# Cross-attention with a routed FFN on one core: value matmuls at the end of the next step, slots worked two to three pairs apart, and maximum matmuls that no one reads in the last two groups

## The chip, the cores and the metric
The kernel is written in Bass and runs on one core of one Trainium2 chip. The metric is the device time of one launch in microseconds (us). The engines are PE (matmuls), DVE (vector), ACT (activations), POOL (GpSimd) and SP (which issues most DMAs); each works through its own list of instructions in the order written, and they meet only at semaphores (`wait_ge`, `then_inc`).

## The reference
`x` and `ctx` are 8 batches of 512 rows of 256 numbers. What is computed, cut to what matters:

```
xn  = layernorm(x)
q, k, v = xn Wq' + bq, ctx Wk' + bk, ctx Wv' + bv        # 16 heads of 16
z   = softmax(q k') v                                     # per head, over 512 keys
x1  = x + layernorm(z + xn) * gamma + beta
n   = layernorm(x1);  e = argmax over 8 experts of n gate_w'
out = x1 + n + n expert_w[e]'
```

## The kernel before, in words
**Stages.** First q, k and v of the 8 batches are computed (about the first 115 us) and written to scratch in DRAM. Then come 32 groups `G` of four heads, four groups to a batch; then a short piece in which the rows are counted per expert and a table is made; then the slot stage: the rows, sorted by expert into DRAM, are read back in 40 blocks of 128 rows, worked in 20 pairs `q` and written to their places.

**A group.** Loop `G` has four steps `kt` (128 keys each). In a step, PE issues, in this order: `shifted(G, kt, 0)` (score matmul of head 0, into one of three banks), `score_unit(G + 2, 2kt)` (a pair of maximum matmuls, the scores of the group two ahead, only for their row maxima), in step 2 `gates(G - 3)` (expert scores of 128 rows of an earlier group), in step 3 of every fourth group `ranks_of`, then `shifted` 1 and 2, `attend` of the step before (value matmuls, all into bank 6), the second `score_unit`, `shifted` 3, and in step 0 `transpose_x1(G - 3)`. ACT takes the exponential of each score bank (`exponent`, L774); in step 0 it also copies bank 6 of the group before (`take_zT`, L764) and the x1 transposes (`take_xT`, L780). DVE reduces each pair of maximum matmuls (`row_maxima`, L872) and between these eight `unit`s does small work: z's transposes and reciprocal (`token_major`, units 3, 4 and 5), statistics, the gate scores (`take_scores`, unit 4) and, in the groups where a batch ends, the argmax and places of its rows (`find_best` to `destination`).

**What sets the order.** A score matmul may write its bank when the exponential (or `take_xT`) of three entries before has read it (`free_bank`; `st_order` lists the entries). The maximum matmuls, `gates` and `ranks_of` share two double banks in turn, in the order of `mx_order`: entry n waits until entries up to n - 2 have been read by DVE:

```
pe.wait_ge(max_done, n - 1)                       # score_unit, n = mx_at["mx", G, unit]
pe.wait_ge(max_done, mx_at["gt", T] - 1)          # gates
```

`attend(4G)`, the first of a group, waits until `take_zT(G - 1)` has emptied bank 6. The last two groups have no `score_unit`.

**The slot stage.** Per pair `q`: SP loads two blocks (`load_row`, into a ring of RP blocks; a slot is free again after `keep_sum` and `row_targets`); DVE takes mean and variance (`row_bn`, `row_aggr`), ACT the square root (`take_std`), DVE the scales (`row_scales`), ACT the normalized rows (`normalize`, L806); PE transposes them (`transpose_rows`, L1416); ACT writes the high part (`high_xfT`, L822), DVE the low part (`low_xfT`, L1177); PE multiplies by the expert's matrix (`mix`, 12 matmuls at L1210, after two `value_load`s that read the expert from the table); ACT makes x1 + n (`keep_sum`, L814) and DVE adds it (`finish`, L1187); POOL scatters the two blocks to the output (`store_rows`, L674). The orders are written out: PE issues transposes(q+1), mix(q); ACT high(q), keep_sum(q), std(q+2), normalize(q+1); DVE low(q), statistics(q+2), targets(q), finish(q), scales(q+2).

Of the kernel before, what the change touches and what calls it, by code (L numbers as in the profile page):

```python
# [25 lines left out]
P = 128  # L26
# [4 lines left out]
ALU = mybir.AluOpType  # L31
# [11 lines left out]
def xattn_ffn_kernel(nc: bass.Bass, x, ctxT, WqT, bq, WkT, bk, WvT, bv, gamma, beta, gateT, expertT, identity_in, upper_in, out):  # L43
# [19 lines left out]
    XR, RR, RP = 4, 6, 8  # L63
# [4 lines left out]
    for G in range(GALL):  # L68
        for kt in range(TT):
            st_order += [("st", G, kt, h) for h in range(HG)]  # L70
            if G >= 3 and kt == 0:
                st_order.append(("xt", G - 3))
            if G + 2 < GALL:
                mx_order.append(("mx", G + 2, 2 * kt))
            if G >= 3 and kt == 2:
                mx_order.append(("gt", G - 3))
            if G >= 7 and G % 4 == 3 and kt == 3:
                mx_order.append(("ps", (G - 7) // 4))
            if G + 2 < GALL:
                mx_order.append(("mx", G + 2, 2 * kt + 1))  # L80
# [5 lines left out]
    with ExitStack() as ctx:  # L86
# [128 lines left out]
        row_in = [k_free[:, i * RW:(i + 1) * RW] for i in range(RP)]  # L215
        at = RP * RW
        basis = [k_free[:, at + 2 * i * D:at + 2 * (i + 1) * D].rearrange("p (j d) -> p j d", j=2) for i in range(2)]
        at += 4 * D
# [4 lines left out]
        rs4 = work[:, 7204:7216].rearrange("p (i w j) -> p i w j", i=2, w=3)  # L223
# [460 lines left out]
        def _(act):  # L684
# [115 lines left out]
            def normalize(q):  # L800
                i = q % 2
                act.wait_ge(row_scale, 2 * (q + 1))
                if q >= 2:
                    act.wait_ge(xfT_ready, q - 1)
                for j in range(2):
                    nc.scalar.activation(xf[i][:, j, :], row_in[(2 * q + j) % RP][:, 0:D], ACT.Identity,  # L806
                                         scale=rs4[:, i, 0, j:j + 1], bias=rs4[:, i, 1, j:j + 1]).then_inc(xf_done, 1)

            def keep_sum(q):
                i = q % 2  # L810
                if q >= 2:
                    act.wait_ge(result_done, q - 1)
                for j in range(2):
                    nc.scalar.activation(basis[i][:, j, :], row_in[(2 * q + j) % RP][:, 0:D], ACT.Identity,  # L814
                                         scale=rs4[:, i, 2, j:j + 1], bias=rs4[:, i, 1, j:j + 1]).then_inc(basis_done, 1)
# [20 lines left out]
        def _(dve):  # L836
# [196 lines left out]
            for G in range(GALL):  # L1033
                batch_ends = G >= 6 and G % 4 == 2
                batch_next = G >= 7 and G % 4 == 3
                b = (G - 6) // 4
                for unit in range(2 * HG):
                    if G + 2 < GALL:
                        row_maxima(G + 2, G % 2, unit)
                    if unit == 0 and 1 <= G < GALL - 1:  # L1040
                        transpose_max(G + 1, (G + 1) % 2)
                    if unit == 0 and batch_next:
                        find_first(b)
                    if unit == 0 and G >= 8 and G % 4 == 0:
                        destination((G - 8) // 4)
                    if unit == 1 and G >= 2:
                        y_bn(G - 2)
                    if unit == 1 and batch_next:
                        pick(b)
# [8 lines left out]
                    if unit == 5 and batch_ends:  # L1058
                        find_best(b)
                    if unit == 6 and batch_ends:  # L1060
                        find_equal(b)
                    if unit == 6 and batch_next:
                        place(b)
                    if unit == 7 and batch_ends:
                        rank_ties(b)
                    if unit == 7 and batch_next:
                        own_place(b)
# [94 lines left out]
            def row_scales(q):  # L1162
                i = q % 2
                dve.wait_ge(row_std, q + 1)
                if q >= 2:
                    dve.wait_ge(basis_done, 2 * (q - 1))
                nc.vector.reciprocal(rs4[:, i, 0, :], std4[:, i, :]).then_inc(row_rstd, 1)
                dve.wait_ge(row_rstd, q + 1)
                nc.vector.scalar_tensor_tensor(rs4[:, i, 1, :], mv4[:, i, :, 0], -1.0, rs4[:, i, 0, :], ALU.mult, ALU.mult).then_inc(row_scale, 1)
# [35 lines left out]
        @block.tensor  # L1205
        def _(pe):
# [173 lines left out]

            for unit in range(2 * HG):
                score_unit(1, 1, unit)

            for G in range(GALL):
                for kt in range(TT):
# [3 lines left out]
                    if G >= 3 and kt == 2:  # L1389
                        gates(G - 3)  # L1390
                    if G >= 7 and G % 4 == 3 and kt == 3:
                        ranks_of((G - 7) // 4)
                    shifted(G, kt, 1)
                    shifted(G, kt, 2)
                    if TT * G + kt >= 1:
                        attend(TT * G + kt - 1)
                    if G + 2 < GALL:
                        score_unit(G + 2, (G + 2) % NG, 2 * kt + 1)
                    shifted(G, kt, 3)
                    if G >= 3 and kt == 0:  # L1400
                        transpose_x1(G - 3)
            attend(TT * GALL - 1)
# [73 lines left out]
```

## Time and profile before

| | |
|---|---|
| Time, median of 3 runs | 749.67 us (743.21 to 752.16) |
| Profiled execution: its own time / span of its instructions | 748.38 us / 746.6 us |
| Busy in the span | PE 75%, DVE 66%, ACT 55%, POOL 40% |
| Mean granted clock of PE | 0.831 (1.0 is 2.4 GHz, 0.5 is 1.2 GHz) |
| Chain that ended last | PE 64%, ACT 13%, issue 10%, DVE 8%, DMA 2% |

The profile is of one execution. A matmul's record reaches from its start to the modelled end of its results, so two matmuls that follow each other overlap in the records; spaces are therefore taken from start to start. "PEclk" is the clock that the chip granted to PE. A time in brackets is what the engine stood idle before an instruction, with the instruction that let it go as far as the profile can tell; where an instruction waits for several semaphores that name can be wrong. The chain of waits is followed back from the last instruction.

### The profile page before, as it was taken

Reading aid. Unit: us, or ns where it says so; the run is one execution under the profiler, and the core shown is the slowest. Engines: PE = TensorE matmul, PEld = TensorE weight load, DVE = VectorE, ACT = ScalarE, POOL = GpSimd, SP = SyncE. Lnnn points to the kernel's source line nnn. Section 1 sums busy time; section 2 is a strip of 40 time slices with the busy share of each in tenths; the row PEclk is TensorE's granted clock in tenths of the full one; section 3 lists DMA queues with packets and bytes.
Section 4 is the critical chain, followed back from the end, with each engine's and each line's share of the span. In section 5 each row is a group of like instructions: output and inputs, shape, how many; then the busy total and the mean of one; then the engine's idle time right before and its main releaser. Section 6 shows DMA issues by size and latency. Waiting matters only on the chain.

```text
span 746.6 us, 10547 instructions
## 1 busy us (share of the span) xinstructions
PE 562.8 (75%) x3052; PEld 298.7 (40%) x3052; DVE 494.3 (66%) x995; ACT 413.3 (55%) x805; POOL 296.4 (40%) x513
## 2 busy tenths in 40 slices
PE   5999879988988888888888888888931544454453
PEld 4888633333333333333333333333221433344342
DVE  6888787988888888888888888886152233223321
ACT  5566526766667667667677667677513333333340
POOL 7222130443346345445456666646350222222222
PEclk8999957999999999999999999999555555555555
DMA  7899751324323224225324223221013111211100
GB/s 240 295 331 323 262 146 54 103 56 119 92 62 101 76 61 118 60 60 195 96 65 119 61 76 103 60 74 35 1 42 85 58 51 51 76 56 54 51 32 15
DMA packets 62598, 74.92 MB, mean 100 GB/s; under 512 B 21966, under 2 KB 37710, under 8 KB 62288
## 3 DMA queue, kind: packets, MB, share of 16 engines
q1 hardware_dynamic: 59088, 65.86, 30.2%
q0 software_dynamic: 3456, 8.41, 3.1%
q8 instruction: 25, 0.41, 0.2%
q14 instruction: 29, 0.24, 0.1%
HBM read 46.95 MB, written 28.33 MB: 101 GB/s over the span
## 4 chain that ended last, share of the span: by engine, by line
PE 64%; ACT 13%; issue 10%; DVE 8%; DMA 2%; SPq 1%; POOL 1%; ACTq 0%; POOLq 0%; DVEq 0%
PE ps L1350 18%; PE ps L1210 14%; PE ps L1335 14%; PE ps L1230 8%; ACT work L774 6%; DVE row_max L872 3%; PE ps L1416 3%; ACT work L806 3%; PE ps L1366 2%; ACT zT L764 2%; DVE work L1139 2%; PE ps L1256 2%; PE ps L1273 1%; ACT work L780 1%; DMA sh_scr<-shift_parts 1%
## 5 line engine op out<-in xcount | busy, mean ns | idle before, releaser
L872 DVE TENSOR_REDUCE row_max<-ps 128x2 f32<-128x1024 f32 x256 | 307.1, 1211 | 72.1 <-PE ps L1230 71.6
L774 ACT ACTIVATE work<-ps 128x512 f32<-128x512 f32 x512 | 272.3, 604 | 135.4 <-PE ps L1335 135.3
L1335 PE MATMUL ps<-q_op,k_op 50*128 50x512 f32 x512 | 173.2, 465 | 20.1 <-ACT work L774 10.7
L1350 PE MATMUL ps<-work,v_aug 128*32 128x512 f32 x1024 | 149.3, 658 | 0.8 <-ACT work L774 0.7
L1230 PE MATMUL ps<-k_op,q_op 48*128 48x512 f32 x512 | 133.8, 487 | 5.3 <-DVE row_max L872 5.3
L1335 PEld LDWEIGHTS ps<-q_op,k_op 50*128 50x128 f32 x512 | 75.7, 198 | 79.8 <-ACT work L774 44.0
L1230 PEld LDWEIGHTS ps<-k_op,q_op 48*128 48x128 f32 x512 | 54.9, 198 | 124.8 <-DVE row_max L872 56.2
L674 POOL DMA_INDIRECT out<-q_free,work x40 | 39.4, 985 | 138.8 <-DVE q_free L1187 132.7
L1416 PE MATMUL ps<-identity,work 128*128 128x128 f32 x80 | 22.3, 434 | 90.2 <-ACT work L806 90.2
L1187 DVE TENSOR_TENSOR q_free<-ps,k_free 128x512 f32<-128x512 f32 x20 | 13.8, 692 | 112.4 <-PE ps L1210 112.4
L798 ACT ACTIVATE work<-work,eps 128x2 f32<-128x2 f32 x20 | 5.9, 295 | 91.2 <-DVE work L1148 91.2
L1416 PEld LDWEIGHTS ps<-identity,work 128*128 128x128 f32 x80 | 14.3, 217 | 95.8 <-ACT work L806 79.1
L956 DVE STREAM_TRANSPOSE zt<-zT 128x256 f32<-128x256 f32 x64 | 38.5, 606 | 15.1 <-ACT zT L764 15.1
L549 POOL TENSOR_TENSOR shift_parts<-maxT,shift_parts 128x32 fp32r<-128x32 f32 x32 | 8.2, 256 | 99.8 <-ACT shift_parts L709 99.6
L594 POOL TENSOR_TENSOR z_sb<-zt,recip 128x256 f32<-128x256 f32 x32 | 19.9, 623 | 65.8 <-DVE recip L959 65.8
L1210 PE MATMUL ps<-experts_hi,xfT_hi 128*128 x80 | 36.4, 455 | 9.7 <-issue 8.4
L1366 PE MATMUL ps<-gate_mid,work 128*128 128x8 f32 x128 | 20.4, 268 | 26.8 <-ACT work L774 25.4
L634 POOL DMA_INDIRECT sorted_scr<-rows,work x32 | 32.4, 1011 | 10.1 <-issue 8.6
L545 POOL TENSOR_TENSOR experts_hi<-work,experts_hi 128x1024 fp32r<-128x1024 f32 x7 | 16.9, 2409 | 44.0 <-ACT experts_hi L715 44.0
L1350 PEld LDWEIGHTS ps<-work,v_aug 128*32 128x32 f32 x1024 | 20.8, 111 | 33.7 <-issue 17.6
L1366 PEld LDWEIGHTS ps<-gate_mid,work 128*128 128x128 f32 x128 | 18.3, 206 | 39.8 <-ACT work L774 36.5
L1210 PE MATMUL ps<-experts_hi,xfT_lo 128*128 x80 | 33.1, 414 | 0.0
(157 smaller groups left out, 869.4 us busy)
## 6 DMA issues: line engine op xcount, KB each, us to landing
op_scr<-parts SPq DMA_DIRECT2D x32, 512.0 KB, 4.0
q_op<-op_scr SPq DMA_DIRECT2D x64, 128.0 KB, 2.7
k_op<-op_scr SPq DMA_DIRECT2D x64, 128.0 KB, 2.9
k_free<-sorted_scr SPq DMA_DIRECT2D x40, 128.5 KB, 2.1
work<-in_ctxT SPq DMA_DIRECT2D x8, 512.0 KB, 5.7
work<-in_x SPq DMA_DIRECT2D x8, 512.0 KB, 6.0
q_op<-op_scr SPq DMA_DIRECT2D x64, 64.0 KB, 2.5
k_op<-op_scr SPq DMA_DIRECT2D x64, 64.0 KB, 2.8
```

The lines of the kernel that those rows point to most:

```text
L634: nc.gpsimd.indirect_dma_start(sorted_scr, bass.IndirectOffsetOnAxis(ap=dest[:, b % 2, t:t + 1], axis=0), rows[:, TT * b + t, :], None).th ...
L674: nc.gpsimd.indirect_dma_start(out_rows, bass.IndirectOffsetOnAxis(ap=out_at[:, i % RR:i % RR + 1], axis=0), results[i % RR], None, bounds ...
L774: nc.scalar.activation(probs[:, s % STEPS, h, :], st_bank("st", G, kt, h), ACT.Exp).then_inc(exp_done, 1)
L806: nc.scalar.activation(xf[i][:, j, :], row_in[(2 * q + j) % RP][:, 0:D], ACT.Identity, scale=rs4[:, i, 0, j:j + 1], bias=rs4[:, i, 1, j:j ...
L872: nc.vector.reduce_max(row_max[:, i, unit:unit + PAIRS * TT + 1:PAIRS * TT], mx_bank("mx", G, unit), AX_X).then_inc(max_done, 1)
L956: nc.vector.transpose(zt[:, i, half, :], zT[:, i, :].rearrange("p (a c) -> p c a", c=DH)[:, half]).then_inc(zt_done, 1)
L1210: ins = nc.tensor.matmul(dst, l, r, start=(n == 0), stop=(n == len(pairs) - 1))
L1230: ins = nc.tensor.matmul(bank[:, par, :], q_op[rows_of, pair, qt * P:(qt + 1) * P], k_op[rows_of, pair, :], start=True, stop=True)
L1335: nc.tensor.matmul(bank, k_op[rows_of, pair, kt * P:(kt + 1) * P], q_op[rows_of, pair, :], start=True, stop=True).then_inc(st_ready, 1)
L1350: ins = nc.tensor.matmul(ps[2 * DH * h:2 * DH * (h + 1), ZT_BANK, :], v_aug[:, G % 2, kt, h, :], probs[:, s % STEPS, h, :], start=(kt == 0 ...
L1366: ins = nc.tensor.matmul(mx_bank("gt", T)[:, 0, 0:E], xT[:, T % 2, c, :], gate_mid[:, c, :], start=(c == 0), stop=(c == KC - 1))
L1416: ins = nc.tensor.transpose(ps[:, XFT_BANKS[i], at:at + P], xf[i][:, j, c * P:(c + 1) * P], identity[:, :])
```

## The change
In the loop, PE issues `attend` of the step before as the last thing of a step, `gates` in step 3 after `ranks_of`; ACT runs `take_zT` in step 1 after the exponential of head 1. DVE's small work moves to later units to match. In the last two groups PE issues pairs of maximum matmuls (`stay_active`) into banks that hold nothing then; no one reads them. In the slot stage the orders are written further apart, the ring of loaded blocks has 12 places instead of 8, the scales four instead of two, and `basis` lies elsewhere.

```diff
-    XR, RR, RP = 4, 6, 8
+    XR, RR, RP = 4, 6, 12
 # mx_order, per step kt
-            if G >= 3 and kt == 2:
-                mx_order.append(("gt", G - 3))
             if G >= 7 and G % 4 == 3 and kt == 3:
                 mx_order.append(("ps", (G - 7) // 4))
+            if G >= 3 and kt == 3:
+                mx_order.append(("gt", G - 3))
...
 # ACT, loop
                         exponent(G, kt, h)
...
-                    if kt == 0 and G >= 1:
-                        take_zT(G - 1)
+                        if kt == 1 and h == 1 and G >= 1:
+                            take_zT(G - 1)
 # ACT, slots
-            take_std(0)
-            take_std(1)
+            for q in range(3):
+                take_std(q)
             normalize(0)
+            normalize(1)
+            high_xfT(0)
             for q in range(PQ):
-                high_xfT(q)
+                if q + 1 < PQ:
+                    high_xfT(q + 1)
+                if q + 2 < PQ:
+                    normalize(q + 2)
+                if q + 3 < PQ:
+                    take_std(q + 3)
                 keep_sum(q)
-                if q + 2 < PQ:
-                    take_std(q + 2)
-                if q + 1 < PQ:
-                    normalize(q + 1)
 # DVE, loop: after the maximum of each unit
-                    if unit in (3, 4) and G >= 1:
-                        token_major(G - 1, unit - 3)
-                    if unit == 4 and G >= 3:
-                        take_scores(G - 3)
-                    if unit == 5 and G >= 1:
-                        token_major(G - 1, 2)
...
+                    if unit in (4, 5) and G >= 1:
+                        token_major(G - 1, unit - 4)
                     if unit == 6 and batch_next:
                         place(b)
+                    if unit == 6 and G >= 3:
+                        take_scores(G - 3)
+                    if unit == 6 and G >= 1:
+                        token_major(G - 1, 2)
...
 # DVE, slots
-            for q in range(2):
                 row_scales(q)
+            row_bn(2)
+            row_aggr(2)
+            row_scales(2)
+            low_xfT(0)
             for q in range(PQ):
-                low_xfT(q)
-                if q + 2 < PQ:
-                    row_bn(q + 2)
-                    row_aggr(q + 2)
-                row_targets(q)
-                finish(q)
-                if q + 2 < PQ:
-                    row_scales(q + 2)
+                if q + 1 < PQ:
+                    low_xfT(q + 1)
+                if q + 3 < PQ:
+                    row_bn(q + 3)
+                    row_aggr(q + 3)
+                if q >= 1:
+                    row_targets(q - 1)
+                    finish(q - 1)
+                if q + 3 < PQ:
+                    row_scales(q + 3)
+            row_targets(PQ - 1)
+            finish(PQ - 1)
 # PE, loop
+            def stay_active(G, unit):
+
+                pe.wait_ge(max_done, mx_at["mx", GALL - 1, 2 * HG - 1] + 1)
+                for par in (1, 0):
+                    rows_of = slice(HALF * par, HALF * par + ROWS)
+                    pair, qt = PAIRS * (G % NG) + unit // TT, unit % TT
+                    nc.tensor.matmul(ps[:, 3 + 2 * par, :], q_op[rows_of, pair, qt * P:(qt + 1) * P], k_op[rows_of, pair, :],
+                                     start=True, stop=True)
...
                     shifted(G, kt, 0)
                     if G + 2 < GALL:
                         score_unit(G + 2, (G + 2) % NG, 2 * kt)
-                    if G >= 3 and kt == 2:
-                        gates(G - 3)
+                    else:
+                        stay_active(G, 2 * kt)
                     if G >= 7 and G % 4 == 3 and kt == 3:
                         ranks_of((G - 7) // 4)
+                    if G >= 3 and kt == 3:
+                        gates(G - 3)
                     shifted(G, kt, 1)
                     shifted(G, kt, 2)
-                    if TT * G + kt >= 1:
-                        attend(TT * G + kt - 1)
                     if G + 2 < GALL:
                         score_unit(G + 2, (G + 2) % NG, 2 * kt + 1)
+                    else:
+                        stay_active(G, 2 * kt + 1)
                     shifted(G, kt, 3)
                     if G >= 3 and kt == 0:
                         transpose_x1(G - 3)
+                    if TT * G + kt >= 1:
+                        attend(TT * G + kt - 1)
 # PE, slots
             transpose_rows(0)
+            transpose_rows(1)
             for q in range(PQ):
-                if q + 1 < PQ:
-                    transpose_rows(q + 1)
                 mix(q)
+                if q + 2 < PQ:
+                    transpose_rows(q + 2)
```

## Rows read from the trace of the kernel before

**Rows 1.** Windows: us, busy of each engine, PEclk (granted clock), DMA share, GB/s.
```profile
302.80:306.20 3.40, 3.40 (x17) 1.36 (x15) 1.81 (x4) 1.36 (x3) 1.05 (x2) 0.50 0.14 41
...
527.00:543.00 16.00, 15.31 (x60) 4.93 (x56) 2.45 (x11) 7.76 (x15) 4.72 (x9) 0.50 0.00 1
660.00:747.00 87.00, 39.26 (x156) 32.81 (x156) 21.65 (x87) 24.53 (x51) 19.91 (x21) 0.58 0.13 42
```

**Rows 2.** Timeline of PE over three groups: start, us, line, op; x1 transposes.
```profile
297.01 0.44 PE L1359 MATMUL ps<-identity,rows 128*128 128x128 f32 x2
...
311.50 0.44 PE L1359 MATMUL ps<-identity,rows 128*128 128x128 f32 x2
...
325.35 0.44 PE L1359 MATMUL ps<-identity,rows 128*128 128x128 f32 x2
```

**Rows 3.** Timeline of one group, all engines; in brackets the idle time before.
```profile
500.61 1.07 PE L1350 MATMUL ps<-work,v_aug 128*32 128x512 f32 x8
...
502.26 0.44 PE L1359 MATMUL ps<-identity,rows 128*128 128x128 f32 x2
...
502.86 0.59 ACT L764 ACTIVATE zT<-ps 128x512 f32<-128x512 f32 x1
...
504.21 1.06 PE L1350 MATMUL ps<-work,v_aug 128*32 128x512 f32 x8
...
505.20 0.50 PE L1230 MATMUL ps<-k_op,q_op 48*128 48x512 f32 x2
...
505.74 1.23 DVE L872 TENSOR_REDUCE row_max<-ps 128x2 f32<-128x1024 f32 x1 [0.81 <-PE ps L1230]
...
506.88 0.60 DVE L956 STREAM_TRANSPOSE zt<-zT 128x256 f32<-128x256 f32 x1
...
507.11 0.58 PE L1366 MATMUL ps<-gate_mid,work 128*128 128x8 f32 x4 [0.94 <-ACT work L774]
507.40 1.19 DVE L872 TENSOR_REDUCE row_max<-ps 128x2 f32<-128x1024 f32 x1
...
508.06 1.07 PE L1350 MATMUL ps<-work,v_aug 128*32 128x512 f32 x8
...
510.90 1.06 PE L1350 MATMUL ps<-work,v_aug 128*32 128x512 f32 x8
```

**Rows 4.** Timeline of the slot stage, from one mix to the next.
```profile
703.96 0.58 PE L1210 MATMUL ps<-experts_hi,xfT_hi 128*128 x1 [0.47 <-issue]
...
706.93 0.69 DVE L1187 TENSOR_TENSOR q_free<-ps,k_free 128x512 f32<-128x512 f32 x1 [5.87 <-PE ps L1210]
...
707.87 0.68 DVE L1177 TENSOR_TENSOR xfT_lo<-ps,xfT_hi 128x512 fp32r<-128x512 f32 x1
...
709.54 0.29 ACT L798 ACTIVATE work<-work,eps 128x2 f32<-128x2 f32 x1 [4.43 <-DVE work L1148]
...
709.70 0.99 POOL L674 DMA_INDIRECT out<-q_free,work  x1 [0.30 <-issue]
709.74 1.08 ACT L806 ACTIVATE work<-k_free,work 128x256 f32<-128x256 f32 x2
...
710.87 1.11 PE L1416 MATMUL ps<-identity,work 128*128 128x128 f32 x4 [3.98 <-ACT work L806]
712.02 0.60 ACT L822 ACTIVATE xfT_hi<-ps 128x512 fp32r<-128x512 f32 x1 [1.20 <-PE ps L1416]
...
712.37 0.58 PE L1210 MATMUL ps<-experts_hi,xfT_hi 128*128 x1 [0.39 <-issue]
```

**Rows 5.** Chain of waits, first and last mix: start us, us, what.
```profile
577.89 2.92 PE ps L1210 x12
...
732.15 2.94 PE ps L1210 x12
```

**Rows 6.** Timeline of PE in the last group: its first and last value matmuls.
```profile
525.13 1.93 PE L1350 MATMUL ps<-work,v_aug 128*32 128x512 f32 x8
...
541.63 1.94 PE L1350 MATMUL ps<-work,v_aug 128*32 128x512 f32 x8 [0.69 <-ACT work L774]
```

More of the change, by code:

```diff
@@ L215, in xattn_ffn_kernel @@
         row_in = [k_free[:, i * RW:(i + 1) * RW] for i in range(RP)]
+        basis = [work[:, 3072 + 2 * i * D:3072 + 2 * (i + 1) * D].rearrange("p (j d) -> p j d", j=2) for i in range(2)]
         at = RP * RW
-        basis = [k_free[:, at + 2 * i * D:at + 2 * (i + 1) * D].rearrange("p (j d) -> p j d", j=2) for i in range(2)]
-        at += 4 * D
         xf = [work[:, 6144 + 2 * i * D:6144 + 2 * (i + 1) * D].rearrange("p (j d) -> p j d", j=2) for i in range(2)]
@@ L222, in xattn_ffn_kernel @@
         std4 = work[:, 7200:7204].rearrange("p (i j) -> p i j", i=2)
-        rs4 = work[:, 7204:7216].rearrange("p (i w j) -> p i w j", i=2, w=3)
+        rs4 = work[:, 7204:7228].rearrange("p (i w j) -> p i w j", i=4, w=3)
         counts, blocks, ends, ends_all, grow, grow2, total2 = [k_free[:, at + E * i:at + E * (i + 1)] for i in range(7)]
@@ L805, in normalize @@
                 for j in range(2):
-                    nc.scalar.activation(xf[i][:, j, :], row_in[(2 * q + j) % RP][:, 0:D], ACT.Identity,
-                                         scale=rs4[:, i, 0, j:j + 1], bias=rs4[:, i, 1, j:j + 1]).then_inc(xf_done, 1)
+                    nc.scalar.activation(xf[q % 2][:, j, :], row_in[(2 * q + j) % RP][:, 0:D], ACT.Identity,
+                                         scale=rs4[:, q % 4, 0, j:j + 1], bias=rs4[:, q % 4, 1, j:j + 1]).then_inc(xf_done, 1)
             def keep_sum(q):
-                i = q % 2
                 if q >= 2:
@@ L813, in keep_sum @@
                 for j in range(2):
-                    nc.scalar.activation(basis[i][:, j, :], row_in[(2 * q + j) % RP][:, 0:D], ACT.Identity,
-                                         scale=rs4[:, i, 2, j:j + 1], bias=rs4[:, i, 1, j:j + 1]).then_inc(basis_done, 1)
+                    nc.scalar.activation(basis[q % 2][:, j, :], row_in[(2 * q + j) % RP][:, 0:D], ACT.Identity,
+                                         scale=rs4[:, q % 4, 2, j:j + 1], bias=rs4[:, q % 4, 1, j:j + 1]).then_inc(basis_done, 1)
             def high_xfT(q):
@@ L1048, in _ @@
                     if unit == 1 and batch_next:
-                        pick(b)
+                        rank_ties(b)
                     if unit == 2 and G >= 2:
                         y_aggr(G - 2)
-                    if unit in (3, 4) and G >= 1:
-                        token_major(G - 1, unit - 3)
-                    if unit == 4 and G >= 3:
-                        take_scores(G - 3)
-                    if unit == 5 and G >= 1:
-                        token_major(G - 1, 2)
[L1058 to L1061, printed above, removed]
+                    if unit == 2 and batch_next:
+                        find_first(b)
+                    if unit == 3 and batch_next:
+                        pick(b)
+                    if unit in (4, 5) and G >= 1:
+                        token_major(G - 1, unit - 4)
                     if unit == 6 and batch_next:
                         place(b)
+                    if unit == 6 and G >= 3:
+                        take_scores(G - 3)
+                    if unit == 6 and G >= 1:
+                        token_major(G - 1, 2)
                     if unit == 7 and batch_ends:
-                        rank_ties(b)
+                        find_best(b)
                     if unit == 7 and batch_next:
@@ L1162, in row_scales @@
             def row_scales(q):
-                i = q % 2
+                i = q % 4
                 dve.wait_ge(row_std, q + 1)
-                if q >= 2:
-                    dve.wait_ge(basis_done, 2 * (q - 1))
-                nc.vector.reciprocal(rs4[:, i, 0, :], std4[:, i, :]).then_inc(row_rstd, 1)
+                if q >= 4:
+                    dve.wait_ge(basis_done, 2 * (q - 3))
+                nc.vector.reciprocal(rs4[:, i, 0, :], std4[:, q % 2, :]).then_inc(row_rstd, 1)
                 dve.wait_ge(row_rstd, q + 1)
-                nc.vector.scalar_tensor_tensor(rs4[:, i, 1, :], mv4[:, i, :, 0], -1.0, rs4[:, i, 0, :], ALU.mult, ALU.mult).then_inc(row_scale, 1)
+                nc.vector.scalar_tensor_tensor(rs4[:, i, 1, :], mv4[:, q % 2, :, 0], -1.0, rs4[:, i, 0, :], ALU.mult, ALU.mult).then_inc(row_scale, 1)
                 nc.vector.tensor_scalar(rs4[:, i, 2, :], rs4[:, i, 0, :], 1.0, None, ALU.add).then_inc(row_scale, 1)
```

3 lines of the change are left out of this document (1 added, 2 removed).

## The prediction

> **What bounds the kernel now.** I read the granted clock by windows first, then the order of PE's work in the loop over groups, then one pair of slots at the end. [rows 1] split the span: in the last of the 32 attention groups PE is busy 15.31 of 16.00 us at a granted clock of 0.50 (the 1.2 GHz level), and the last 87 us show PE busy 39.26, DVE 21.65, ACT 24.53 us: no engine is half used there, so a chain of waits sets that end. [rows 2] are the x1 transposes, one per group: the spaces are 14.49 us for a group in which the clock drops, at 302.80 [rows 1], and 13.85 for one with `ranks_of`.
>
> [rows 3] show one plain group, without either. Its value matmuls (`attend`, L1350) start at 500.61, 504.21, 508.06, 510.90: steps of 3.60, 3.85, 2.84, and a fourth of 2.84 makes 13.13, the plain group. The 3.60 step waits for ACT, which puts `take_zT` (0.59) ahead of `take_xT`, and the third score matmul needs that bank. The 3.85 step waits for DVE: the maximum that starts at 505.74 must end before `gates` at 507.11, so 1.37 from its start. After that it is 0.95 to the next value matmuls.
>
> [rows 4] show one pair in the slot stage: mix at 703.96, its sum (`finish`) at 706.93, then low part 707.87, statistics, `take_std` 709.54, `normalize` 709.74, transposes 710.87, high part 712.02, next mix 712.37. All of it is one chain of 8.41 us, because `normalize(q+1)` stands behind `take_std(q+2)` on ACT, and that behind `finish(q)` on DVE. From the first mix to the last [rows 5] it is 732.15 - 577.87 = 154.28 us for 19 intervals.
>
> **The slot stage.** Nothing is added but a longer prefetch. PE now issues mix(q), then transposes(q+2); ACT issues high(q+1), normalize(q+2), std(q+3), keep_sum(q); DVE finishes q-1. So mix(q) finds both halves ready. What remains are two rings. PE's: transposes to mix 1.50 (710.87 to 712.37, the two `value_load`s included), mix to its end 2.97 (703.96 to 706.93): 4.47, in series [rows 4]. ACT and DVE's: high 0.60, low to std 1.67 (707.87 to 709.54), std to the next on ACT 0.20 (709.54 to 709.74), keep_sum, taken as `normalize`'s 1.08: about 3.5. `normalize` falls into ACT's wait for the statistics. In the rows a mix runs at the low clock (the mean of the stage is 0.58 [rows 1]); as PE would rest under a fifth of the time, I expect the 2.4 GHz level for part of the stage, where PE's ring is below ACT's 3.5. I take 3.9 between 3.5 and 4.47, nearer the ring that the clock doesn't touch. Then 18 x 3.9 + 2.97 (the last mix has no transposes ahead of it) = 73.2, a gain of **81.1**; the bounds are 88.3 and 70.9. The other queues hold: POOL's two indirect stores per pair take 0.99 each with 0.30 ahead of it [rows 4], 2.6 a pair; SP loads 12 rows ahead instead of 8, a load waits for `keep_sum` and `row_targets` of six pairs before, and with targets now one pair later that leaves over an iteration. `row_targets(q-1)` and `finish(q-1)` also wait for stores of three pairs earlier; these were issued over two iterations before. I leave the first mix where it is (it now stands behind a third pair's statistics, but no longer behind the chain).
>
> Here a page can be held against a row. The row has 1.50 us between transposes and mix, and I count it whole. The Trainium skill, page "TensorE: Matmul & The Clock Gate", section "Architectural detail: the array is 16× 32×32, not 1× 128×128", gives PE a queue of 64 entries; if the `value_load`s run ahead while older matmuls drain, only the transposes' own 1.1 us would stay, PE's ring would be about 4.1 at the low clock, and by an estimate from it the sum 3 us shorter. No row separates the two.
>
> **The loop.** attend moves behind the fourth score matmul; `gates` moves from the third step to the fourth; zT is taken in the second step. Laid out with [rows 3]:
> - First step: 3.60 less zT's 0.59: 3.0.
> - Plain step: value matmuls to next 0.99 (504.21 to 505.20), then eight score matmuls whose waits are now covered by the 0.99: 2.5 (at least 2.4 if nothing waits, at most the 2.84 of before).
> - Second step: attend(4G) now waits for zT, which stands between ACT's second and third exponential: 2.5 + 0.59 = 3.1.
> - Third and fourth together hang on DVE. From the second step's attend: 0.99, an estimated 0.12 for the score matmul ahead, and 0.54 (505.20 to 505.74) to the fifth maximum, 1.14 + 0.52 for it and the first z transpose (505.74, 506.88, 507.40), the same again for the sixth maximum and the second transpose, then the seventh maximum: its reader, the eighth pair of maximum matmuls, may start only 1.37 later, since `gates` has taken the bank between them. Then about 0.7 to attend (estimated under the 0.95 from gates to attend, as gates' own part is gone). Together 1.65 + 3.32 + 1.37 + 0.7 = 7.0.
>
> The new group is 3.0 + 3.1 + 7.0 = 13.1: the waits removed (zT, and `gates` on the fourth maximum) come back as `gates` waiting on the sixth and the eighth maximum pair on the seventh. With ranks ahead of gates, gates itself waits for the seventh maximum, and gates to attend (0.95, with the eighth pair in it some 1.2) follows: 7.5, and the batch's small steps on DVE bring it to 7.9, so 14.0 instead of 13.85. So 21 plain groups give about -1 and six with ranks +1: **nothing**. If the layout is off by 0.3 a group either way, 27 groups give 8 us.
>
> The clock in the loop: it is 0.50 for 302.80 to 306.20 [rows 1], one group in four, 14.49 - 13.13 = 1.36 us each, seven such spaces in all [rows 2]. It begins 5.79 after the x1 transposes (297.01), just where the value matmuls after gates begin (502.26 to 508.06 in the undisturbed group, 5.80): behind a stretch of 2.86 us (504.21 + 0.99 to 508.06) with only score matmuls and the small gates in it. That stretch becomes about 3.5 in the fourth step, so I expect more drops: 12, for **+6.8**; bounds none (-9.5) and all 27 (+27).
>
> **The last two groups.** The added maximum matmuls (32 of them) write banks that no one reads then and wait only for the last maximum. At full clock a step leaves ACT's four exponentials as the longer work, so they cost nothing as long as the clock holds; if it doesn't they cost PE time. What they may save: from 525.13 to 541.63 [rows 6] lie five value groups at the low clock, 1.93 instead of 1.06 [rows 3]: 4.4, and about 1 more on scores and transposes; against it `token_major`'s last step now stands behind `place` and the scores, some 0.5. I take **-5**, bounds +3 and -7.
>
> Sum: 746.6 - 81.1 + 0 + 6.8 - 5 = 667 us span; the profiled run took 748.4, 1.8 more than its span, so 669; the last digit is not known, and I say **668**. The profiled run stands 1.3 under the median of the runs shown.
>
> **The rivals.**
> - The clock drops in every group (0.18): +20 on my sum, **688**. For it: the stretch without value matmuls grows to 3.5 and both new waits lie in it. Against: the next group opens with a dense step, and today's drops end after one. The Trainium skill, same page, section "A second HAM failure mode: psum-queue depth-cycling", says that matmul groups that cycle through PSUM banks with small idles between them make the clock swing between its levels; by it this would be the case, and the rows agree so far that one group in four does it.
> - The loop is freed (0.08): no new wait on DVE shows, the fourth step is 2.5 + 0.95. Then a group is 12.0, 27 x 1.1 = 30 off, no added drops: **632**. Against it: two banks and the order of the maxima.
> - The slot stage is held by its transfers (0.07): row loads or stores come late, 5.5 a pair, 18 x 1.6 = 29 more: **697**. Against it: the loads go out six pairs ahead, the stores have three pairs to land.
> - **Slower** (0.03): the clock falls in the fourth step and stays at 0.50, as it did in the last group [rows 1]. A group then takes the last group's 16.5 (525.13 to 541.63) plus eight maximum pairs at some 0.4: 19.7, +6.6 in 27 groups, 178 in all, **840**. It outweighs the slot stage's 81 from 13 groups on. Against it: with maximum matmuls beside the score matmuls, today's drops were over after 3.4 us.
> - The slot stage doesn't change (0.02), as another wait of equal length takes over: 668 + 81, **749**, no change.
>
> **The numbers.** Forecast 0.62, within 650 to 685; with the rivals' chances as given, the range of 645 to 692 leaves out the freed loop, the late transfers and the slow cases. A measurement of this kernel can tell 2% (15 us) from no change. Faster than 734: 0.62 + 0.18 + 0.08 + 0.07 = 0.95; same 0.02; slower 0.03.
>
> **What would show it.** In the slot stage: mix to mix 3.5 to 4.5 instead of 8.41, ACT and PE both busy over half, `finish` no longer waiting for PE. In the loop: x1 transposes still 13 us apart, `gates` and the eighth maximum pair waiting for DVE, attend(4G) for zT, the wait of the third score matmul for `take_xT` gone. Clock at 1.00 through the last group. It is wrong if mix to mix stays above 5.5, if the groups leave 12.7 to 13.5 without a drop of the clock, or if more than half of them show the drop.

## The result and the profile after

The changed kernel takes **691.19 us** (median of 3 runs, 688.57 to 692.98), before 749.67: ratio 0.9233 [0.9129, 0.9336]. It is faster, by 58 us where 82 were forecast. The profiled execution has a span of 689.4 us (before 746.6) at a mean granted clock of 0.86 (before 0.831).

The difference of the two spans, cut at the same events in both traces:

| stretch | before | after | measured | forecast |
|---|---|---|---|---|
| start to the x1 transposes of group 3 | 147.15 | 142.80 | -4.35 | 0 |
| from there to those of group 29 (26 spaces) | 355.11 | 392.79 | **+37.7** | +6.8 |
| from there to z of the last group (POOL) | 43.47 | 43.41 | 0 | -5 |
| from there to the first mix | 32.14 | 30.88 | -1.3 | 0 |
| first mix to last mix | 154.28 | 64.59 | **-89.7** | -81.1 |
| last mix to the end | 14.45 | 14.92 | +0.5 | 0 |

The sum is -57.2, which is 746.6 - 689.4.

Windows of the kernel after (columns as in [rows 1]): the loop from group 3 to group 29, two pieces of one of its groups, and the slot stage.
```profile
142.80:535.60 392.80, 348.77 (x1852) 144.78 (x1851) 296.56 (x471) 245.34 (x495) 180.18 (x324) 0.84 0.29 79
360.20:363.60 3.40, 2.44 (x19) 1.07 (x11) 3.40 (x7) 1.78 (x5) 1.25 (x2) 1.00 0.02 3
363.60:370.40 6.80, 6.80 (x29) 2.50 (x29) 3.99 (x6) 3.69 (x9) 1.60 (x3) 0.50 0.84 308
...
612.80:672.00 59.20, 39.91 (x276) 32.49 (x275) 43.39 (x180) 47.15 (x104) 31.86 (x33) 1.00 0.40 124
```
The same stretch of the kernel before:
```profile
147.20:502.30 355.10, 309.44 (x1852) 126.06 (x1851) 296.82 (x471) 244.18 (x494) 179.82 (x325) 0.97 0.32 88
```
The whole loop runs at 0.84, before at 0.97. DVE and ACT do nearly the same work in both (DVE 296.56 us here and 296.82 before, ACT 245.34 and 244.18), so nothing was added to them: 37.7 us were added in which PE ran slower or stood. The slot stage has the clock at 1.00, where [rows 1] had a mean of 0.58 at the end.

Timeline of the kernel after, one undisturbed group (all engines; it answers to [rows 3]):
```profile
156.11 0.41 PE L1366 MATMUL ps<-identity,rows 128*128 128x128 f32 x2
...
156.45 1.07 PE L1357 MATMUL ps<-work,v_aug 128*32 128x512 f32 x8
...
158.95 0.60 ACT L763 ACTIVATE zT<-ps 128x512 f32<-128x512 f32 x1
...
159.66 1.06 PE L1357 MATMUL ps<-work,v_aug 128*32 128x512 f32 x8 [0.53 <-issue]
...
162.27 1.07 PE L1357 MATMUL ps<-work,v_aug 128*32 128x512 f32 x8
...
163.10 1.18 DVE L872 TENSOR_REDUCE row_max<-ps 128x2 f32<-128x1024 f32 x1
...
164.43 0.58 PE L1373 MATMUL ps<-gate_mid,work 128*128 128x8 f32 x4 [0.43 <-ACT work L773]
164.73 1.17 DVE L872 TENSOR_REDUCE row_max<-ps 128x2 f32<-128x1024 f32 x1
165.96 0.50 PE L1237 MATMUL ps<-k_op,q_op 48*128 48x512 f32 x2 [0.52 <-DVE row_max L872]
...
166.62 1.07 PE L1357 MATMUL ps<-work,v_aug 128*32 128x512 f32 x8
...
169.39 0.41 PE L1366 MATMUL ps<-identity,rows 128*128 128x128 f32 x2
```
Steps of 3.21, 2.61 and 4.35 from value matmuls to value matmuls, and 13.28 from x1 transposes to x1 transposes. All three new waits are there: the value matmuls at 159.66 for zT (158.95), gates at 164.43 for the sixth maximum (the profile names ACT, whose exponential was long done; the maximum that began at 163.10 ends just before), the eighth pair at 165.96 for the seventh maximum.

The same, PE only, of a group in which the clock falls:
```profile
353.68 0.41 PE L1366 MATMUL ps<-identity,rows 128*128 128x128 f32 x2
...
359.83 1.06 PE L1357 MATMUL ps<-work,v_aug 128*32 128x512 f32 x8
...
362.00 0.58 PE L1373 MATMUL ps<-gate_mid,work 128*128 128x8 f32 x4 [0.44 <-ACT work L773]
...
363.53 0.74 PE L1237 MATMUL ps<-k_op,q_op 48*128 48x512 f32 x2 [0.52 <-DVE row_max L872]
...
364.62 1.93 PE L1357 MATMUL ps<-work,v_aug 128*32 128x512 f32 x8
...
368.69 0.69 PE L1366 MATMUL ps<-identity,rows 128*128 128x128 f32 x2
```
It takes 15.01. From 359.83 to 364.62 there are no value matmuls, the clock is 0.50 from 363.60 (the windows above), and the value matmuls at 364.62 last 1.93 instead of 1.06. In this loop the clock falls 16 times, each time between 9.8 and 12.2 us behind the x1 transposes: in or right behind the fourth step. All six groups with ranks are touched by it; there gates waits longer, 1.34 for the seventh maximum. The clock is low for 122.9 us in all, before for 23.9 us in seven times.

Timeline of the kernel after in the slot stage, one pair (all engines; it answers to [rows 4]):
```profile
640.08 1.07 ACT L811 ACTIVATE work<-k_free,work 128x256 f32<-128x256 f32 x2
...
640.80 0.38 PE L1217 MATMUL ps<-experts_hi,xfT_hi 128*128 x1 [0.93 <-issue]
...
641.06 0.57 ACT L819 ACTIVATE xfT_hi<-ps 128x512 fp32r<-128x512 f32 x1
...
641.67 0.69 DVE L1177 TENSOR_TENSOR xfT_lo<-ps,xfT_hi 128x512 fp32r<-128x512 f32 x1 [0.40 <-ACT xfT_hi L819]
...
642.27 0.74 DVE L1139 BATCH_NORM_STATS2 work<-k_free 128x6 f32<-128x256 f32 x2
...
643.34 0.69 DVE L1187 TENSOR_TENSOR q_free<-ps,work 128x512 f32<-128x512 f32 x1
643.34 0.29 ACT L797 ACTIVATE work<-work,eps 128x2 f32<-128x2 f32 x1 [0.72 <-DVE work L1148]
643.54 1.08 ACT L811 ACTIVATE work<-k_free,work 128x256 f32<-128x256 f32 x2
...
644.26 0.38 PE L1217 MATMUL ps<-experts_hi,xfT_hi 128*128 x1 [0.93 <-DVE q_free L1187]
```
Mix to mix 3.46, where it was 8.41. The ring is ACT's and DVE's: keep_sum 640.08, high part 641.06, low part 641.67, statistics 642.27, std 643.34, the next keep_sum 643.54. PE waits 0.93 before each of the two mixes.

Chain of waits of the kernel after: the first mix, the mix of the last pair but one and the last store (start us, us, what; it answers to [rows 5]). The last mix is not on this chain; the line below it is its first matmul in the timeline of PE:
```profile
609.88 2.92 PE ps L1217 x12
...
672.02 1.69 PE ps L1217 x12
...
680.67 0.98 POOL out L673
```
```profile
674.47 0.38 PE L1217 MATMUL ps<-experts_hi,xfT_hi 128*128 x1 [0.77 <-DVE q_free L1187]
```
A mix lasts 1.69 at the full clock instead of 2.92.

One remark on the runs below: the profiled executions of e1, e3, e5, e6 and e11 were longer than their kernels' fastest runs by 1.5% or more; of them only the spacing of undisturbed groups, the place of a wait and, in e11, the low clock are read, and times come from the ratios or the fastest runs.

### The profile page after: what moved, and what is told of

Same layout as the page of the kernel before. It is cut to its first block, busy times and chain, and to the rows that moved or that the text cites. A ratio compares the mean times of both kernels' runs of the same rounds, so it can differ in the third digit from the quotient of the medians.

```text
span 689.4 us, 10605 instructions
## 1 busy us (share of the span) xinstructions
PE 561.7 (81%) x3084; PEld 288.8 (42%) x3084; DVE 497.1 (72%) x995; ACT 412.7 (60%) x805; POOL 297.9 (43%) x513
## 3 DMA queue, kind: packets, MB, share of 16 engines
q0 software_dynamic: 3456, 8.41, 3.4%
## 4 chain that ended last, share of the span: by engine, by line
PE 57%; DVE 22%; issue 11%; ACT 5%; POOL 2%; DMA 1%; SPq 1%; ACTq 0%; POOLq 0%; DVEq 0%
PE ps L1357 18%; PE ps L1342 16%; DVE row_max L872 11%; PE ps L1237 9%; PE ps L1217 7%; DVE zt L956 5%; ACT work L811 3%; PE ps L1366 2%; PE ps L1263 2%; DVE work L1139 2%; ACT xfT_hi L819 1%; PE ps L1373 1%; PE ps L1268 1%; PE ps L1280 1%; PE ps L1394 1%
## 5 line engine op out<-in xcount | busy, mean ns | idle before, releaser
L1342 PE MATMUL ps<-q_op,k_op 50*128 50x512 f32 x512 | 210.3, 518 | 1.4 <-DVE row_max L872 1.4
L1237 PE MATMUL ps<-k_op,q_op 48*128 48x512 f32 x512 | 178.1, 503 | 17.4 <-DVE row_max L872 17.2
L1357 PE MATMUL ps<-work,v_aug 128*32 128x512 f32 x1024 | 161.0, 705 | 15.8 <-issue 15.6
L1342 PEld LDWEIGHTS ps<-q_op,k_op 50*128 50x128 f32 x512 | 97.4, 217 | 168.1 <-ACT work L773 94.5
L1237 PEld LDWEIGHTS ps<-k_op,q_op 48*128 48x128 f32 x512 | 90.5, 220 | 37.9 <-DVE row_max L872 31.0
L956 DVE STREAM_TRANSPOSE zt<-zT 128x256 f32<-128x256 f32 x64 | 38.5, 605 | 12.8 <-ACT zT L763 12.8
L1217 PE MATMUL ps<-experts_hi,xfT_hi 128*128 x80 | 25.0, 313 | 16.8 <-DVE q_free L1187 13.2
L1436 PE MATMUL ps<-identity,work 128*128 128x128 f32 x80 | 13.9, 302 | 23.2 <-ACT work L804 23.1
L1177 DVE TENSOR_TENSOR xfT_lo<-ps,xfT_hi 128x512 fp32r<-128x512 f32 x20 | 13.8, 692 | 17.4 <-ACT xfT_hi L819 17.4
L695 ACT ACTIVATE parts<-ps,bias_q 128x512 fp32r<-128x512 f32 x16 | 10.2, 685 | 25.1 <-PE ps L1217 25.1
L1217 PEld LDWEIGHTS ps<-experts_hi,xfT_hi 128*128 128x128 f32 x80 | 15.6, 195 | 21.4 <-issue 21.4
```

The lines of the kernel that those rows point to most:

```text
L956: nc.vector.transpose(zt[:, i, half, :], zT[:, i, :].rearrange("p (a c) -> p c a", c=DH)[:, half]).then_inc(zt_done, 1)
L1217: ins = nc.tensor.matmul(dst, l, r, start=(n == 0), stop=(n == len(pairs) - 1))
L1237: ins = nc.tensor.matmul(bank[:, par, :], q_op[rows_of, pair, qt * P:(qt + 1) * P], k_op[rows_of, pair, :], start=True, stop=True)
L1342: nc.tensor.matmul(bank, k_op[rows_of, pair, kt * P:(kt + 1) * P], q_op[rows_of, pair, :], start=True, stop=True).then_inc(st_ready, 1)
L1357: ins = nc.tensor.matmul(ps[2 * DH * h:2 * DH * (h + 1), ZT_BANK, :], v_aug[:, G % 2, kt, h, :], probs[:, s % STEPS, h, :], start=(kt == 0 ...
```

## The experiments

In e1 to e4 one theory is that the loss lies in the loop and is the clock: the two waits of the fourth step make a stretch without value matmuls in which the clock falls. Its rival is that the waits themselves take the time.

**e1_slots**: the loop of before, only the slot stage changed (its orders, 12 places, four scales, as in the diff above).

> Only the slot stage of the change, on the loop of before. From first to last mix the changed kernel took 62.1 us where before took 154.3, and its end after the last mix was 2.9 us longer. If the two parts are independent: 749.7 - 92.1 + 2.9 - 1.3 = about 659 us, ratio 0.88, and x1 transposes 13.14, 13.85 and 14.49 us apart as before. If the slot stage owes its speed to the clock level in which the changed loop ends: mix to mix above 4 us and a time nearer 675.

Median 669.43, fastest run 653.15, on a chip where the kernel before had 742.54 as its fastest. The slot stage's gain doesn't need the new loop: the fastest run lies 35 us under the changed kernel's fastest (688.57). The expectation took the mix at 672.02 for the last one; up to the last, at 674.47, its 62.1 and 2.9 are 64.6 and 0.5, with the same sum.

**e2_loop**: the new loop order alone, old slot stage, no unread maximum matmuls.

> Only the order of the loop (attend, gates, zT and DVE's small work moved), without the unread matmuls and with the slot stage of before. Both theories say slower: the loop of the changed kernel took 37.7 us more from the fourth to the thirtieth x1 transposes and 4 less ahead of them, so 749.7 + 34 = about 784 us, ratio 1.045. If the loss came from the unread matmuls or from the new addresses of the slot stage, it would be within 1% of before.

795.69, ratio 1.0616 [1.0474, 1.0759]: slower. The loop takes 389.39, low clock 109.2 us in 15 stretches, so the loss comes with the loop order. From group 29 to the last z it takes 52.55 instead of 43.47.

**e3_slots_stay**: e1 and the unread maximum matmuls.

> The slot stage and the unread matmuls of the last two groups, on the loop order of before. If the unread matmuls hold the clock in the last two groups: the last group at a granted clock of 1.00, 5 us less than e1_slots, about 654 us. If the clock falls there all the same, or the end hangs on DVE and POOL instead: equal to e1_slots within 2 us.

Median 666.36, fastest 651.25, ratio 0.8752 [0.8599, 0.8905]. In the old order their worth is too small for these times: 2 us between the fastest runs of e1 and e3.

**e4_copies**: the changed kernel, in which PE repeats score matmuls in the fourth step; each copy writes what the bank gets anyway.
```
+                    if G >= 3 and kt == 3:
+                        copies(G, kt, 1, 6 if G >= 7 and G % 4 == 3 else 3)
                         gates(G - 3)
                     shifted(G, kt, 1)
+                    if G >= 3 and kt == 3:
+                        copies(G, kt, 2, 3)
                     shifted(G, kt, 2)
```

> The changed kernel with copies of score matmuls in the fourth step: the second score matmul is issued 3 times more ahead of gates (6 in groups with ranks), the third 3 times more ahead of itself; the copies write the bank that the real one then overwrites, and lie where PE waited for DVE. Theory 1 (the clock falls behind the fourth step's stretch, and only the clock makes the groups longer): clock near 1.00 through the loop, x1 transposes 13.3 us apart (13.9 to 14.2 with ranks), loop 33 us shorter, about 658 us. Theory 2 (the waits on DVE and zT make the groups longer, the clock follows): groups stay at 14.7 or grow, 690 us or more.

659.85, ratio 0.8786 [0.8636, 0.8936]. Windows, the loop from group 3 to 29:
```profile
145.80:500.10 354.30, 335.82 (x2025) 149.97 (x2025) 296.62 (x471) 247.28 (x495) 180.58 (x324) 1.00 0.32 88
```
Its fourth step, timeline of PE:
```profile
165.25 1.06 PE L1365 MATMUL ps<-work,v_aug 128*32 128x512 f32 x8
...
166.59 0.84 PE L1350 MATMUL ps<-q_op,k_op 50*128 50x512 f32 x3
167.42 0.58 PE L1381 MATMUL ps<-gate_mid,work 128*128 128x8 f32 x4
...
167.93 0.96 PE L1350 MATMUL ps<-q_op,k_op 50*128 50x512 f32 x3
...
169.61 1.07 PE L1365 MATMUL ps<-work,v_aug 128*32 128x512 f32 x8
```
From value matmuls to value matmuls it is still 4.36, but filled (L1350 are the copies). More work on PE, and 38.5 us less: the clock stays at 1.00 through all 26 spaces. Plain groups take 13.28, as the undisturbed ones of the changed kernel, groups with ranks 14.78. So DVE's waits are as long as before and cost the layout's share alone; the rest of the loss was the clock. The rival falls. (Of the 14.78 some 0.5 is this run's own, see e7.)

**e5_gates_step2** and **e6_attend_mid**: the changed kernel with one move of the loop undone.
```
 # e5 (mx_order likewise; take_scores in unit 4)
-                    if G >= 3 and kt == 3:
+                    if G >= 3 and kt == 2:
                         gates(G - 3)
 # e6
                     shifted(G, kt, 2)
+                    if TT * G + kt >= 1:
+                        attend(TT * G + kt - 1)
...
                         transpose_x1(G - 3)
-                    if TT * G + kt >= 1:
-                        attend(TT * G + kt - 1)
```

> The changed kernel with one of its loop moves undone: gates (and DVE's reading of its scores) stands in the third step again, in the fourth only in the groups with ranks does anything come between; attend stays at the end of the step and the zT copy in the second step. Theory A (the fourth step, where gates waits for the sixth maximum and the eighth pair for the seventh, is where PE's clock falls; gates' move is what brings the drops): the loop from the x1 transposes of group 3 to those of group 29 goes back to 355, low clock there 24 us or less, time 691 - 38 = 653. Theory B (attend at the end of the step is what brings the drops, since it sends the score matmuls off without dense work between them, wherever gates stands): loop 385 to 393, low clock over 90 us, time 685 to 691. If both moves hold a share: loop about 370, 668.

> The changed kernel with the other loop move undone: attend stands ahead of the second pair of maximum matmuls again, gates stays in the fourth step and the zT copy in the second. Theory A (gates' move brings the drops): the waits on the sixth and seventh maximum stay in the fourth step, low clock stays over 90 us, loop 385 to 393, time about 690. Theory B (attend's place brings them): low clock 24 us or less, loop 355, time 653; with gates behind its maxima and attend between the score matmuls a group may be up to 0.5 longer, 667 at most. Both a share: 668 to 675.

e5: 661.98, ratio 0.8834 [0.8736, 0.8933], below the changed kernel's interval, but 9 above theory A's 653. Undisturbed groups are 12.62 apart, 13.75 with ranks: attend's and zT's moves take 0.5 off the 13.13 of [rows 3], and gates' move puts 0.66 on top of 12.62. Timeline of PE, the x1 transposes around such a group:
```profile
174.56 0.41 PE L1366 MATMUL ps<-identity,rows 128*128 128x128 f32 x2
...
187.18 0.41 PE L1366 MATMUL ps<-identity,rows 128*128 128x128 f32 x2
```
Over 26 spaces the shorter groups alone are 17 to 19 of the 29 us between e5 and the changed kernel; 10 to 13 are left for the clock. e6: median 718.59, fastest 695.36, no interval; undisturbed groups 13.77. Even its fastest run does not come near the 653 to 667 of theory B, so in time gates' move is the costly one. That gates' move alone brings the drops isn't shown: the mean granted clock is 0.876 to 0.890 in the runs behind e5's ratio and 0.899 in e6's fastest run, against 0.853 to 0.864 in the changed kernel and 0.929 to 0.944 in the runs behind e4's ratio. Either move undone wins back a part of the clock, neither all of it. In e5's profiled execution all nine falls lie in the third step, eight of them within 1.3 us behind the sixth pair's wait for DVE, as here at 361.86:
```profile
359.31 0.61 PE L1373 MATMUL ps<-gate_mid,work 128*128 128x8 f32 x4
...
360.70 0.50 PE L1237 MATMUL ps<-k_op,q_op 48*128 48x512 f32 x2 [0.34 <-DVE row_max L872]
...
361.37 1.51 PE L1357 MATMUL ps<-work,v_aug 128*32 128x512 f32 x8
```
(timeline of PE; value matmuls that begin at full clock take 1.06).

**e7_copies_gates**: e4 without the three copies of head 2.

> The changed kernel with the repeated score matmuls of the experiment before, but only those ahead of gates (three of head 1, six in groups with ranks); the three of head 2 ahead of the eighth maximum pair are left out. If the stretch of gates' wait is the one in which the clock falls: loop 354 to 357, as with both, time 655 to 660. If the wait of the eighth pair is: loop about 390, 690. If each alone can bring a drop: in between, low clock 30 to 80 us, 665 to 680.

663.52, ratio 0.89 [0.8796, 0.9005]; the loop by windows:
```profile
144.30:504.80 360.50, 331.65 (x1947) 141.51 (x1947) 296.67 (x471) 245.42 (x495) 180.06 (x324) 0.97 0.31 86
```
Three falls instead of 16: filling one half of the stretch takes most of them away. Its undisturbed groups with ranks are 14.30 apart, e4's 14.78: the copies of head 2 cost 0.5 there. Timeline of PE, the x1 transposes around such a group:
```profile
197.43 0.41 PE L1374 MATMUL ps<-identity,rows 128*128 128x128 f32 x2
...
211.74 0.41 PE L1374 MATMUL ps<-identity,rows 128*128 128x128 f32 x2
```

**e11_copies_step1**, the control: the copies of e4 in the second step (`kt == 1` instead of `kt == 3`).

> A control for the repeated score matmuls: the changed kernel with as many of them per group as in the kernel that held the clock in the fourth step (three of head 1 and three of head 2, three more with ranks), but in the second step, where PE waits 0.53 for the zT copy and for no maximum. Theory A1 (it is the unfilled stretch of the fourth step itself in which the clock falls; work elsewhere does not help): low clock in the loop over 90 us as in the changed kernel, loop 390 to 400, time 690 to 700, up to 1.0 a group more where six matmuls of some 0.24 stand behind a wait of 0.53. Theory A2 (what counts is PE's work per group, wherever it is done): low clock under 30 us, loop 355 to 375, time 660 to 680.

686.59, ratio 0.9071 [0.8999, 0.9143]. In time the same matmuls are worth far less here than in e4 ([0.8636, 0.8936]), and against the changed kernel's [0.9129, 0.9336] a gain isn't shown. The loop by windows:
```profile
144.30:531.70 387.40, 336.40 (x2025) 147.57 (x2024) 297.81 (x471) 248.25 (x495) 180.87 (x324) 0.93 0.29 80
```
The clock, though, is neither theory's: 10 falls and 58.0 us low, where A1 had over 90 and A2 under 30, and a mean granted clock of 0.903 to 0.922 in the runs behind the ratio, about that of e7 (0.910 to 0.922). So the copies hold a good part of the clock from another step too; that the empty stretch alone decides isn't shown. It is paid for: undisturbed groups are 13.72, so 0.44 of each is the copies' own time. In the fourth step the copies lie in waits, cost nothing in plain groups (13.28 with and without them), and hold the whole clock.

**e8_before_copies**: the old loop order with copies ahead of gates and of ranks, the new slot stage and the unread matmuls.

> The loop order of the kernel before (attend ahead of the second maximum pair, gates in the third step, zT in the first), with three repeated score matmuls of head 1 ahead of gates and three more ahead of ranks, the slot stage of the changed kernel and its unread maximum matmuls in the last two groups. If a filled wait holds the clock in this order too: no low clock in the loop, groups 13.13 and 13.85 apart, loop 352 instead of 355 to 365, time 355 less 352 under the best runs of this kernel without the copies, 648 to 652, and no long spell at the low clock, so the runs lie close together. If the drops of this order start elsewhere than at gates: loop 355 to 366 as without the copies, 651 to 668. A rival has the copies cost their own time in front of gates, 3 x 0.25 a group: loop 372, 670.

654.61, ratio 0.8756 [0.8591, 0.8922], as e3. One low stretch is left in the loop, and it has another cause. Timeline of PE:
```profile
353.50 0.40 PE L1342 MATMUL ps<-q_op,k_op 50*128 50x512 f32 x1
356.49 0.79 PE L1342 MATMUL ps<-q_op,k_op 50*128 50x512 f32 x1 [2.60 <-DMA q_op<-sh_scr]
```
A load of shifted rows came late; the two groups there took 17.56 and 17.85 instead of 13.13 and 13.85. The other 24 spaces show no low clock, so the drops of [rows 2] are gone, but that gain is too small to see in the ratios. Why the load is late was not tried.

**e9_gates2_copies**: e5 with three copies ahead of gates, two of head 2 behind it, three ahead of ranks.

> The changed kernel with gates in the third step (as in the experiment before), and with repeated score matmuls that only write once more what they write anyway: three of head 1 ahead of gates, two of head 2 ahead of itself in the same step, three of head 1 ahead of ranks. In the kernel without the copies the undisturbed groups were 12.62 apart and 13.75 with ranks, and its clock fell in the third step, at the wait of the sixth maximum pair. If the unfilled wait is what lets the clock fall here too, and the copies hold it: low clock in the loop under 10 us, loop 21 x 12.62 + 6 x 13.75 = 347.5 less the first group's part, 344 to 350, time 645 to 650, the shortest of all. If the third step's dense part is too short even when filled: loop 355 to 370, 655 to 670. If the copies stand in DVE's way (they delay the sixth pair): groups of 13.0, loop 357, 657.

648.68, ratio 0.874 [0.8545, 0.8935], fastest run 642.53: the lowest time of all, though its interval overlaps those of e3, e4 and e8. The loop by windows:
```profile
143.00:486.10 343.10, 321.43 (x1999) 143.28 (x1999) 296.81 (x471) 243.92 (x495) 179.89 (x323) 1.00 0.33 90
```
Groups of 12.70, and 343.1 where the copies of e4 left 354.3. Three waits for loads of shifted rows take 4.7 us in this loop; that they are what limits it next wasn't tried.

**e10_copies_no_stay**: e4 without the unread maximum matmuls.

> The changed kernel with the repeated score matmuls in the fourth step (all six, nine with ranks) and without the unread maximum matmuls of the last two groups, so that those are priced from a loop that comes in at full clock. As forecast in the terms of the sum (they hold the clock in the last groups and save 5 against 0.5 lost): x1 transposes of group 29 to the z of the last group 48 to 50 instead of 44.6, low clock from group 30 on, time 659 to 665 with 655 to 660 as the kernel with them. If they are worth nothing or cost time: 43 to 45, no difference in time.

667.97, ratio 0.8982 [0.8847, 0.9117]. Its loop equals e4's (354.26), but from group 29 to the last z it takes 53.69 instead of 44.63. Windows of its last groups:
```profile
520.40:560.00 39.60, 34.68 (x119) 14.15 (x119) 7.82 (x31) 14.81 (x29) 13.82 (x25) 0.50 0.02 7
```
Without them the clock falls in group 30 and stays low: in this order they are worth 9.1 us.

## Why the prediction was right and where it was wrong

**The way and the slot stage** were right in the mechanism. Of the two rings the forecast named, ACT's and DVE's at "about 3.5" holds (3.46). The other, PE's 4.47, was too long: its "transposes to mix 1.50" holds a wait for the high part (712.02 in [rows 4]) that the longer prefetch takes out. At the low clock the first two mixes of e7 are 3.43 apart (its clock is 0.50 up to 582.7; timeline of PE):
```profile
577.90 0.58 PE L1217 MATMUL ps<-experts_hi,xfT_hi 128*128 x1 [0.69 <-ACT xfT_hi L819]
...
580.63 1.06 PE L1445 MATMUL ps<-identity,work 128*128 128x128 f32 x4
581.33 0.56 PE L1217 MATMUL ps<-experts_hi,xfT_hi 128*128 x1
```
So the 3.9, taken "between 3.5 and 4.47" for the low clock's sake, was too long at either level. That term was mis-sized by 8.6 us: 89.7 gained, where 81.1 was forecast and 88.3 was the upper bound.

**The step that failed** is "The clock in the loop ... so I expect more drops: 12, for +6.8". The mechanism stood there, a stretch without value matmuls behind gates that grows, and its place too; the count and the price did not hold. There are 16 drops, and each costs more: the loop with the clock held (e4) is 354.3, without 392.8, so 38.5 / 16 = 2.4 a drop instead of 1.36 (2.6 with the 351.4 of the next paragraph). The forecast's own sign of being wrong came with it, more than half of the groups show the drop: 16 of 26. The price of before came from drops of 3.40 us; here the low stretch lasts 6.8 us or more in 15 of the 16. The rival "the clock drops in every group" comes closest: its 27 x 1.36 = 37 for all the drops is about the 38.5 measured, by fewer and longer ones, and its 688 lies 3 from the result; with both its count and its price off, that is luck. "The next group opens with a dense step, and today's drops end after one" was the argument against it; it did not hold. What that rival cited from the Trainium skill (page "TensorE: Matmul & The Clock Gate", section "A second HAM failure mode: psum-queue depth-cycling"), that small idles between groups of matmuls make the clock swing between its levels, agrees with this trace: waits of 0.43 and 0.52 in the fourth step (164.43, 165.96), and 16 falls in it or right behind. Which idles do it the trace doesn't say outright; the 0.53 in the second step of the same loop (159.66) is followed by no fall.

**The loop's layout** was forecast at "nothing", with 8 us if it were off by 0.3 a group. Undisturbed, the 26 spaces are now 354.3 (e4); before they would be 20 x 13.13 + 6 x 13.85 = 345.7. So the layout costs +8.6 at most. With e7's 14.30 for the groups with ranks the 26 spaces come to 20 x 13.28 + 6 x 14.30 = 351.4, and the layout to +5.7: 0.18 more than the forecast 13.1 in plain groups, 0.3 more than the forecast 14.0 with ranks. Of the +37.7, then, 6 to 9 is layout, and the rest, 29 to 32, is the clock: what the 16 drops cost less the 9.4 of the old ones. The freed loop didn't come. What the forecast summed to nothing was two things, told apart by e5: attend at the end of the step, with zT in the second, is good for 0.5 a group, gates in the fourth step takes more than that back.

**The last two groups**: "-5" became 0. The unread matmuls are worth 9.1 (e10 against e4), but the new order had put about as much on (52.55 in e2 against 43.47 before), and in the profiled execution the clock was low again for 10.2 us from 544.5. The 5.4 did not hold in the old order either: in e8, whose clock is 1.00 from group 29 to past the last z, that stretch takes 41.07, 2.4 less than before.

**The ends**: -4.35 in the first groups, where the low clock was over sooner, was in no term. Nor is it shown to be the change's: in the eight runs below that have this loop order, or most of it, the x1 transposes of group 3 start between 143.03 and 149.55. Behind the last mix the +0.5 is two things. At the full clock the last mix is over 1.2 sooner, but POOL's last stores follow each other at 1.29 (678.09, 679.38, 680.67) and the last one goes out 1.7 later behind the last `finish` than before: its 2.6 a pair was counted as covered by the ring, and behind the last mix there is no ring to cover it.

Against the forecast sum the loop put 31 us on and the last groups 5, and the slot stage took 8.6, the first groups 4.35 and the rest 0.8 off: 22 more than 667, and with the 1.8 outside the span 691 instead of 668. Without the slot stage's extra the loop's miss would have shown in full.

## What to carry to other kernels

When a move lengthens a stretch in which PE only has small matmuls and waits, price it with the clock falling in most rounds and staying low into the next, not by the drops seen today. Such a stretch can be filled with matmuls that rewrite what the bank gets anyway: here that took 38 us off where they lay in PE's waits (e4). The same matmuls in another step held a good part of the clock too, but took time of their own, and no gain is shown for them (e11). A move with two halves (attend, gates) is priced by half, since one can be worth keeping without the other.

## What was not expected of the hardware

That added matmuls shorten a loop: e4 has 173 more PE matmuls than the changed kernel in this loop (x2025 against x1852 in the windows) and is 38.5 us shorter. That in a single wait of 2.60 us for a load the clock falls for 17.1 us through two groups (e8), longer than any drop behind a wait for DVE in the changed kernel's loop (13.7), while behind a like wait of 2.69 us in e9 it was low for 3.4 us. What ends a low stretch early or late isn't settled by these runs.
